# Laying the one-hot rows of a degree count with the tile index innermost instead of the node column

## The chip, the cores and the metric

The kernel runs on one core of one Trainium2 chip. Its time is the device time of that core in microseconds (us). The engines are named as in the profile: PE is TensorE (PEld its weight loads), DVE is VectorE, ACT is ScalarE, POOL is GpSimd, and SPq, POOLq and the like are the queues from which DMAs are issued.

## What is computed

Two layers of a graph network over 6250 nodes with 128 features and 106,250 edges. The first layer needs, for every node, its degree: the number of edges that end in it.

```python
def _L0_gnn_ref(x, edge_index, W, b):
    xw = x @ W
    ones = jnp.ones(dst.shape, dtype=x.dtype)
    deg = jax.ops.segment_sum(ones, dst, num_segments=n)
    dinv = jnp.where(deg > 0, jax.lax.rsqrt(deg), 0.0)
    norm = dinv[src] * dinv[dst]
    msg = xw[src] * norm[:, None]
    out = jax.ops.segment_sum(msg, dst, num_segments=n) + b
    return jax.nn.relu(out)
```

Around it, x is layer-normalised and passed through a relu, the layer is added to x, and a second layer (attention over the edges, a segment sum, a layer norm) is added again. The change touches only the computation of `deg`.

## The kernel before

The kernel is a sequence of blocks. In the first, the destination and source indices of the edges lie as 832 tiles of 128 edges, one edge per partition and one tile per column (`ET` = 832). The degree count works like this: a destination is split into `dhi`, the node divided by 64, and `dlo`, the node modulo 64. For each tile DVE makes two one-hot matrices, `ohhi` (128 edges by `HALVES` = 98 values) and `ohlo` (128 edges by `HALF` = 64 values), by comparing a row of counting numbers (`iota_h`) with the tile's column of `dhi` or `dlo`. PE then multiplies them, `ohlo` as weights (64 columns) and `ohhi` as the moving operand (98 columns), and accumulates all 832 products in one PSUM tile, `ps_deg` (the profile calls it `ps_sort`, whose memory it shares).

DVE makes the one-hots of `BATCH` = 16 tiles in one pair of instructions (L342 and L343). There are `SLOTS` = 2 buffers, so a round (`round(i)`) fills two slots, and there are 26 rounds, 52 slots. Before it fills a slot, DVE waits for `hot_used`, which PE raises when its 16 matmuls on that slot's earlier content are done; PE waits for `hot_lanes`, which DVE raises when the slot is full. Round 0 stands alone; rounds 1 to 13 are each followed by four `bn_stats` of x (L352), which wait for the load of x. Then DVE reduces `dst_rows` (L355, L356), waits for POOL's `moments` and ACT's square root, makes the scale of the layer norm (L361, L362), and goes on with rounds 14 to 25 without anything between them. After the last slot PE closes `ps_deg`, and `by_half` (L371), `deg` (L705), `dinv` (L377), `h` scaled by it (L381) and the store of the table `y_tab` follow. POOL's gathers from `y_tab` start the rest of the kernel.

The DVE comparison wants both 16-bit operands to be read with neighbouring elements side by side. `dhi` holds one value per tile, and in the layout `[slot, tile, column]` that value has to be repeated along the columns. So two copies (L324, L326) write every value twice, into `dhi_twice` and `dlo_twice`, and the comparison's innermost dimension is a pair of columns.

Meanwhile ACT runs `sum_below` (L683), the counts of edges by source bucket, from the moment `sbk` is ready (L334), then the normalisation `h` (L700), then the rest of `sum_below`. SP has issued all input loads at the start.

Of the kernel before, what the change touches and what calls it, by code (L numbers as in the profile page):

```python
# [4 lines left out]
F32, F16, BF16 = mybir.dt.float32, mybir.dt.float16, mybir.dt.bfloat16  # L5
I32, U16 = mybir.dt.int32, mybir.dt.uint16
ALU = mybir.AluOpType
ACT = mybir.ActivationFunctionType
# [3 lines left out]
P = 128  # L12
# [13 lines left out]
ET = BODIES * BODY  # L26
EG = BODIES * GROUPS
LAST_TILE, LAST_FILL = EDGES // P, EDGES % P
HALF, HALVES = P // 2, 2 * NB
BATCH, SLOTS = 16, 2  # L30
# [27 lines left out]
def build(nc, x_in, src_in, dst_in, dst_rows_in, w0_in, b0_in, wqkv_in, bqkv_in, gamma_in, beta_in,  # L58
# [6 lines left out]
    def sem(name):  # L65
        return ctx.enter_context(nc.semaphore(name))
# [7 lines left out]
    with ctx:  # L74
# [58 lines left out]
        with ExitStack() as c1, nc.Block() as block:  # L133
            def sb1(name, shape, dt=F32):
                return c1.enter_context(nc.sbuf_tensor(name, shape, dt))

            def ps1(name, shape):
# [3 lines left out]
            iota_h = sb1("iota_h", [P, 512], F16)  # L141
# [24 lines left out]
            dlo = sb1("dlo", [P, SORT_T], F16)  # L166
            dhi = sb1("dhi", [P, SORT_T], F16)
# [10 lines left out]
            tiles = sb1("tiles", [P, 2, NB])  # L178
# [11 lines left out]
            sort_v1 = sb1("sort_v1", [P, 2, SORTS, P], F16)  # L190
# [1 line left out]
            sort_hi = sb1("sort_hi", [P, 2, SORTS, max(WIDTH)], F16)  # L192

            flat_hi = sort_hi[:, :, :, :].rearrange("p a b c -> p (a b c)").bitcast(BF16)
            ohlo = flat_hi[:, 0:SLOTS * HALF * BATCH].rearrange("p (a b c) -> p a b c", a=SLOTS, b=BATCH)
            ohhi = flat_hi[:, SLOTS * HALF * BATCH:SLOTS * (HALF + HALVES) * BATCH].rearrange("p (a b c) -> p a b c", a=SLOTS, b=BATCH)
            twice_at = SLOTS * (HALF + HALVES) * BATCH
            dlo_twice, dhi_twice = (flat_hi[:, twice_at + n * 2 * ET:twice_at + (n + 1) * 2 * ET].bitcast(F16)
                                    .rearrange("p (t two) -> p t two", two=2) for n in range(2))
            tile_f, first_f = (flat_hi[:, n * 2 * SORT_T:(n + 1) * 2 * SORT_T].bitcast(F32) for n in range(2))  # L200
            b0_high = dhi[:, 0:2 * D].bitcast(BF16).rearrange("p (a b) -> p a b", a=2)
            b0_low = dlo[:, 0:4 * D].bitcast(F32).rearrange("p (a b) -> p a b", a=2)
# [9 lines left out]
            ps_row, ps_cnt, ps_deg = ps_sort[0][0], ps_sort[0][1], ps_sort[1][0]  # L212
# [3 lines left out]
            iota_ready, const_ready = sem("iota_ready"), sem("const_ready")  # L216
            ends_ready, rows_done = sem("ends_ready"), sem("rows_done")
            stats_done = sem("stats_done")
            shifted_ready, tiles_deg_done = sem("shifted_ready"), sem("tiles_deg_done")
            lanes_ready, deg_done = sem("lanes_ready"), sem("deg_done")  # L220
            hot_lanes, hot_used = sem("hot_lanes"), sem("hot_used")
            var_ready, std_done, norm_ready, h_done = sem("var_ready"), sem("std_done"), sem("norm_ready"), sem("h_done")
# [19 lines left out]
            def _(sp):  # L242
# [16 lines left out]
                sp.wait_ge(y_stored, 16 * Y_PARTS)  # L259


            in_twos = lambda t: t.rearrange("p k (c two) -> p k c two", two=2)
            every = lambda width: iota_h[:, 0:width].rearrange("p (c two) -> p c two", two=2)\
                .unsqueeze(1).to_broadcast([P, BATCH, width // 2, 2])
            each = lambda twice, tiles, width: twice[:, tiles, :].unsqueeze(2).to_broadcast([P, BATCH, width // 2, 2])

            @block.gpsimd
            def _(pool):
# [19 lines left out]
            def _(v):  # L288
# [32 lines left out]
                past = slice(LAST_TILE, LAST_TILE + 1)  # L321
                then(nc.vector.tensor_scalar(dlo[:, past], dlo[:, past], bad[:, :], None, ALU.add))
                nc.vector.memset(dlo[:, LAST_TILE + 1:ET], 2048.0).then_inc(lanes_ready, 1)
                nc.vector.tensor_copy(dhi_twice[:, :, :], dhi[:, 0:ET].unsqueeze(2).to_broadcast([P, ET, 2]))  # L324
                v.wait_ge(lanes_ready, 1)
                nc.vector.tensor_copy(dlo_twice[:, :, :], dlo[:, 0:ET].unsqueeze(2).to_broadcast([P, ET, 2])).then_inc(lanes_ready, 1)  # L326


                v.wait_ge(in_src, 16)
# [7 lines left out]
                def round(i):  # L337
                    for n in range(SLOTS):

                        v.wait_ge(hot_used, i * SLOTS + n + 1)  # L340
                        tiles = ds((i * SLOTS + n) * BATCH, BATCH)
                        nc.vector.tensor_tensor(in_twos(ohhi[:, n, :, :]), every(HALVES), each(dhi_twice, tiles, HALVES), ALU.is_equal)  # L342
                        nc.vector.tensor_tensor(in_twos(ohlo[:, n, :, :]), every(HALF), each(dlo_twice, tiles, HALF), ALU.is_equal).then_inc(hot_lanes, 1)  # L343

                v.wait_ge(lanes_ready, 2)
                round(0)
                with v.Fori(0, NODE_QUADS) as i:
                    round(i + 1)
                    v.wait_ge(in_x, 16)
                    part = ds(i * QUAD, QUAD)  # L350
                    for k in range(QUAD):
                        nc.vector.bn_stats(stats[:, part, :][:, k:k + 1, :], x[:, part, :][:, k:k + 1, :]).then_inc(stats_done, 1)  # L352
# [11 lines left out]
                with v.Fori(NODE_QUADS + 1, ROUNDS) as i:  # L364
                    round(i)
# [307 lines left out]
            def _(act):  # L673

                def sum_below(begin, end):

                    with act.Fori(begin, end) as i:
                        for n, unused in enumerate((tmp_f, away)):
                            b = i * 2 + n

                            act.wait_ge(below_ready, b + 1)
                            for part in range(2):
                                last = nc.scalar.activation(unused[:, PARTS[part]], sbk[:, PARTS[part]], ACT.Relu, bias=iota[:, ds(b + 1, 1)],  # L683
                                                            scale=-1.0, accum_out=below[:, part, ds(b + 2, 1)])
                            last.then_inc(below_ready, 1)
# [2 lines left out]
                act.wait_ge(const_ready, 1)  # L688

                nc.scalar.activation(warm[:, :], ones[:, 0:1], ACT.Sqrt)  # L690
                act.wait_ge(buckets_ready, 1)
                sum_below(0, EARLY)
                act.wait_ge(var_ready, 1)
# [3 lines left out]
                with act.Fori(0, NODE_QUADS) as n:  # L697
                    for k in range(QUAD):
                        j = n * QUAD + k
                        last = nc.scalar.activation(h[:, ds(j, 1), :], x[:, ds(j, 1), :], ACT.Relu, bias=nbias[:, ds(j, 1)],  # L700
                                                    scale=rstd[:, ds(j, 1)])
# [72 lines left out]
            def _(pe):  # L774
# [12 lines left out]
                with pe.Fori(0, ROUNDS) as i:  # L787
                    for n in range(SLOTS):
                        pe.wait_ge(hot_lanes, (i + 1) * SLOTS + n + 1)
                        for k in range(BATCH):  # L790
                            last = nc.tensor.matmul(ps_deg[0:HALF, 0:HALVES], ohlo[:, n, k, :], ohhi[:, n, k, :], start=False, stop=False)
                        last.then_inc(hot_used, 1)
                nc.tensor.matmul(ps_deg[0:HALF, 0:HALVES], zeros_h[:, 0:HALF], zeros_h[:, 0:HALVES], start=False, stop=True).then_inc(deg_done, 1)

# [2 lines left out]
                for n in range(2):  # L797
                    last = nc.tensor.matmul(ps_deg[:, HALVES:HALVES + NB], shifted[0:HALF, (1 - n) * HALF:(1 - n) * HALF + P],
                                            by_half[0:HALF, :].rearrange("p (j b) -> p j b", b=2)[:, :, n], start=n == 0, stop=n == 1)
# [3 lines left out]
                for n in range(2):  # L803
                    last = nc.tensor.matmul(ps_row[0:1, n * EG:(n + 1) * EG], ends_f[:, n:n + 1], ident[0:EG, 0:EG], start=True, stop=True)
# [42 lines left out]
                for part in range(2):  # L847
# [16 lines left out]
                    if part > 0:  # L864

                        pe.wait_ge(bk_ready, 2)
                        for g in range(ST // P):
                            c = g * P
                            last = nc.tensor.matmul(ps_sort[0][c // 512][0:1, c % 512:c % 512 + P], bk[:, 0, g:g + 1], ident[:, :],
                                                    start=True, stop=True)  # L870
# [3 lines left out]
                    for m in range(2):  # L874
                        last = nc.tensor.matmul(ps_sort[part][m][:, 0:w], zeros_h[:, 0:P], zeros_h[:, 0:w], start=False, stop=True)
# [4 lines left out]
        with ExitStack() as c3, nc.Block() as block:  # L880
            def sb3(name, shape, dt=F32):
                return c3.enter_context(nc.sbuf_tensor(name, shape, dt))
# [5 lines left out]
            a = sb3("a", [P, 2, QUAD, D])  # L888
# [674 lines left out]
```

## Time and profile before

| what | value |
|---|---|
| median of 3 runs | 2479.27 us (2478.63 to 2484.03) |
| the profiled execution | 2478.63 us, span of its trace 2476.8 us |
| mean granted TensorE clock | 0.83 |
| busy share of the span | DVE 72%, POOL 71%, PE 65%, ACT 43% |
| the degree count in the trace | first slot filled from 10.42 us, last matmul at 103.34 us |
| from 130 us on | the two gather loops and the final layer norm |

The profiled execution took 1.8 us more than its span; a time is compared with the execution's own 2478.63 us. Times of rows are us from the start of the span. A row of the timeline has the start, the duration, the engine, the line and operation, the output and its inputs, and how long the engine sat idle before it and for whom. Adjacent instructions may overlap by some tens of ns.

### The profile page before, as it was taken

How to read it: one execution, taken by the hardware profiler on the slowest of the kernel's cores; microseconds unless marked ns; L12 is line 12 of the kernel's file. 1: busy time of each engine (PE TensorE's matmuls, PEld its weight loads, DVE VectorE, ACT ScalarE, POOL GpSimd, SP SyncE). 2: the span in 40 equal slices, each digit the busy share in tenths (PEclk: the TensorE clock that was granted, in tenths of full speed). 3: DMA queues.
4: the chain of work that ended last, by engine and by line, in shares of the span. 5: the costliest groups of instructions: out<-in, count | busy, mean ns of one | idle time of the engine just before them, and what ended most of it. 6: DMA issues, size and time to landing. Idle time of an engine off the chain costs nothing. (4 is left out here: it accounts for less than half of the span.)

```text
span 2476.8 us, 39856 instructions
## 1 busy us (share of the span) xinstructions
PE 1603.1 (65%) x9620; PEld 1278.8 (52%) x9621; DVE 1781.5 (72%) x4809; ACT 1075.6 (43%) x3047; POOL 1758.9 (71%) x1772
## 2 busy tenths in 40 slices
PE   5433437777776877677786676676666666666661
PEld 4333435555454545455565565565565566565550
DVE  9988887666666876757776666666666666666667
ACT  8734438666767676767662111111111111111113
POOL 0077777777777777777735777777777777777765
PEclk8856668889898988988998878978888888978885
DMA  2111111111111111111114333333333333333341
GB/s 86 54 46 44 47 47 48 49 49 50 51 51 49 52 48 50 49 50 51 49 48 125 105 105 104 105 105 104 105 104 104 104 105 102 104 105 104 103 98 53
DMA packets 84223, 186.36 MB, mean 75 GB/s; under 512 B 27773, under 2 KB 41213, under 8 KB 84069
## 3 DMA queue, kind: packets, MB, share of 16 engines
q0 software_dynamic: 68096, 167.88, 24.9%
q1 hardware_dynamic: 16101, 18.19, 2.2%
q8 instruction: 9, 0.15, 0.0%
q14 instruction: 17, 0.14, 0.0%
HBM read 173.11 MB, written 12.85 MB: 75 GB/s over the span
## 5 line engine op out<-in xcount | busy, mean ns | idle before, releaser
L282 POOL DMA_INDIRECT rows<-y_tab,idx x832 | 868.5, 1044 | 308.3 <-issue 307.7
L1178 POOL DMA_INDIRECT kv_rows<-kv_tab,kv_idx x864 | 825.0, 955 | 274.5 <-issue 203.5
L1335 PE MATMUL ps_q<-q,hotT 128*128 x1744 | 314.2, 336 | 204.6 <-ACT hotT L1297 204.5
L760 ACT ACTIVATE sort_v<-sort_t,staged,minus 128x128 f16<-128x128 f16 x914 | 360.7, 480 | 150.0 <-PE ps_sort L857 148.4
L1335 PEld LDWEIGHTS ps_q<-q,hotT 128*128 128x128 f32 x1744 | 265.2, 233 | 258.4 <-issue 258.4
L599 DVE TENSOR_SCALAR sort_v<-iota_h,staged 128x128 f16<-128x128 f16 x748 | 248.0, 332 | 185.1 <-PE ps_sort L857 184.8
L815 PE MATMUL ps_sum<-rows,hot 128*128 128x128 f32 x1664 | 261.1, 323 | 175.9 <-DMA rows<-y_tab,idx 157.9
L857 PE MATMUL ps_sort<-sort_hi,sort_v 128*128 128x496 f16 x1662 | 362.4, 376 | 0.0
L815 PEld LDWEIGHTS ps_sum<-rows,hot 128*128 128x128 f32 x1664 | 250.6, 238 | 192.8 <-issue 146.4
L1201 DVE TENSOR_TENSOR prod<-ps_q,kv_rows 128x512 f32<-128x512 f32 x216 | 149.2, 691 | 272.2 <-DMA kv_rows<-kv_tab,kv_idx 272.2
L1313 ACT ACTIVATE msg<-attc 128x32 f32<-128x32 f32 x216 | 49.5, 229 | 662.2 <-DVE attc L1213 662.2
L1345 PE MATMUL ps_m<-msg,kv_hot 128*128 128x136 f32 x1728 | 305.3, 333 | 0.0
L752 ACT ACTIVATE sort_t<-iota_h,minus 128x128 f16<-128x128 f16 x831 | 250.9, 387 | 113.8 <-DVE minus L591 113.8
L815 PE MATMUL ps_more<-rows,more_hot 128*128 128x128 f32 x768 | 151.5, 378 | 209.7 <-DMA rows<-y_tab,idx 200.0
L1345 PEld LDWEIGHTS ps_m<-msg,kv_hot 128*128 128x128 f32 x1728 | 286.8, 243 | 0.0
L601 DVE TENSOR_SCALAR sort_hi<-iota_h,staged 128x496 f16<-128x496 f16 x831 | 285.3, 351 | 0.0
L1326 PE MATMUL ps_hT<-ident,kv_hot 128*128 128x128 f32 x876 | 156.1, 306 | 176.5 <-DVE kv_hot L1192 175.6
L1236 DVE TENSOR_TENSOR acc<-acc,ps_m 128x136 f32 x864 | 247.4, 286 | 22.5 <-PE ps_m L1345 21.3
L815 PEld LDWEIGHTS ps_more<-rows,more_hot 128*128 128x128 f32 x768 | 141.0, 283 | 225.0 <-issue 224.8
L857 PEld LDWEIGHTS ps_sort<-sort_hi,sort_v 128*128 128x128 f16 x1662 | 164.4, 99 | 175.2 <-issue 5.6
L1297 ACT ACTIVATE hotT<-ps_hT 128x512 f32<-128x512 f32 x218 | 130.1, 597 | 234.7 <-PE ps_hT L1326 234.7
L1326 PEld LDWEIGHTS ps_hT<-ident,kv_hot 128*128 128x128 f32 x876 | 109.8, 157 | 213.1 <-DVE kv_hot L1192 212.5
(234 smaller groups left out, 1856.0 us busy)
## 6 DMA issues: line engine op xcount, KB each, us to landing
kv_rows<-kv_tab,kv_idx POOLq DMA_INDIRECT x864, 2.7
rows<-y_tab,idx POOLq DMA_INDIRECT x832
kv_tab<-kv SPq DMA_DIRECT2D x12, 512.0 KB, 2.9
x<-x_in SPq DMA_DIRECT2D x1, 3328.0 KB, 13.8
out<-h SPq DMA_DIRECT2D x12, 256.0 KB, 2.0
y_tab<-h SPq DMA_DIRECT2D x1, 1088.0 KB, 6.5
y_tab<-h SPq DMA_DIRECT2D x1, 960.0 KB, 5.7
y_tab<-h SPq DMA_DIRECT2D x1, 704.0 KB, 4.1
```

The costliest lines, as they stand in the source:

```text
L282: pool.indirect_dma_start(out=rows[:, k * SPAN + n, :], out_offset=None, in_=y_tab, in_offset=bass.IndirectOffsetOnAxis(ap=idx[:, k, n:n + ...
L599: nc.vector.tensor_scalar(sort_v2[:, k % 2, m, :], iota_h[:, 0:P], staged[:, LO, c:c + 1], staged[:, V2, c:c + 1], ALU.is_equal, ALU.mult)
L601: last = nc.vector.tensor_scalar(sort_hi[:, k % 2, m, 0:WIDTH[part]], iota_h[:, 0:WIDTH[part]], staged[:, HI, c:c + 1], None, ALU.is_equal)
L752: last = nc.scalar.activation(sort_t[:, k % 2, m, :], iota_h[:, 0:P], ACT.Abs, bias=minus[:, LO, k * SORTS + m:k * SORTS + m + 1])
L760: last = nc.scalar.activation(to[:, k % 2, m, :], sort_t[:, k % 2, m, :], ACT.Relu, bias=staged[:, v, c:c + 1], scale=minus[:, v, c:c + 1])
L815: last = nc.tensor.matmul(ps[:, 0:D], hots[:, n, :], rows[:, k * SPAN + n, :], start=n == 0, stop=n == SPAN - 1)
L857: last = nc.tensor.matmul(ps[:, 0:w], values[:, k % 2, m, :], sort_hi[:, k % 2, m, 0:w], start=False, stop=False)
L1178: pool.indirect_dma_start(out=rows[:, u, k, :], out_offset=None, in_=kv_tab, in_offset=bass.IndirectOffsetOnAxis(ap=idx[:, u, k:k + 1], ax ...
L1236: nc.vector.tensor_tensor(acc[:, ds(b, 1), :], acc[:, ds(b, 1), :], ps_m[u % 2][k // 2][:, k % 2:k % 2 + 1, 0:MSG], ALU.add).then_inc(tile ...
L1326: last = nc.tensor.transpose(ps_hT[u % 2][:, k, :], hot[:, u, k, :], ident[:, :])
L1335: last = nc.tensor.matmul(ps_q[u % 2][:, k, :], hotT[:, u % 2, k, :], q[:, ds(buckets[k], 1), :], start=True, stop=True)
L1345: last = nc.tensor.matmul(ps_m[u % 2][k // 2][:, k % 2, 0:MSG], hot[:, u, k, :], msg[:, u, k, :], start=True, stop=True)
```

## The change

The one-hots are laid out as `[slot, column, tile]`: the 16 tiles lie innermost. A tile's column of `dhi` values is then read as it lies, 16 neighbours, and repeated over the columns by a step of zero, so the doubled copies are gone. The counting numbers in turn have to be repeated 16 times each: a new tile `iota_b` (128 partitions by 128 columns by 16), written once by ACT into memory that `sort_v1` uses later. PE reads one tile's one-hot with a step of 16 elements, 32 bytes, both for the weights and for the moving operand.

```diff
-            ohlo = flat_hi[:, 0:SLOTS * HALF * BATCH].rearrange("p (a b c) -> p a b c", a=SLOTS, b=BATCH)
-            ohhi = flat_hi[:, SLOTS * HALF * BATCH:SLOTS * (HALF + HALVES) * BATCH].rearrange("p (a b c) -> p a b c", a=SLOTS, b=BATCH)
-            twice_at = SLOTS * (HALF + HALVES) * BATCH
-            dlo_twice, dhi_twice = (flat_hi[:, twice_at + n * 2 * ET:twice_at + (n + 1) * 2 * ET].bitcast(F16)
-                                    .rearrange("p (t two) -> p t two", two=2) for n in range(2))
+            ohlo = flat_hi[:, 0:SLOTS * HALF * BATCH].rearrange("p (a b c) -> p a b c", a=SLOTS, b=HALF)
+            ohhi = flat_hi[:, SLOTS * HALF * BATCH:SLOTS * (HALF + HALVES) * BATCH].rearrange("p (a b c) -> p a b c", a=SLOTS, b=HALVES)
+            iota_b = sort_v1[:, :, :, :].rearrange("p a b c -> p (a b c)")[:, 0:P * BATCH].rearrange("p (a b) -> p a b", a=P)
...
-            in_twos = lambda t: t.rearrange("p k (c two) -> p k c two", two=2)
-            every = lambda width: iota_h[:, 0:width].rearrange("p (c two) -> p c two", two=2)\
-                .unsqueeze(1).to_broadcast([P, BATCH, width // 2, 2])
-            each = lambda twice, tiles, width: twice[:, tiles, :].unsqueeze(2).to_broadcast([P, BATCH, width // 2, 2])
+            every = lambda width: iota_b[:, 0:width, :]
+            each = lambda columns, tiles, width: columns[:, tiles].unsqueeze(1).to_broadcast([P, width, BATCH])
...
-                nc.vector.tensor_copy(dhi_twice[:, :, :], dhi[:, 0:ET].unsqueeze(2).to_broadcast([P, ET, 2]))
-                v.wait_ge(lanes_ready, 1)
-                nc.vector.tensor_copy(dlo_twice[:, :, :], dlo[:, 0:ET].unsqueeze(2).to_broadcast([P, ET, 2])).then_inc(lanes_ready, 1)
...
-                        nc.vector.tensor_tensor(in_twos(ohhi[:, n, :, :]), every(HALVES), each(dhi_twice, tiles, HALVES), ALU.is_equal)
-                        nc.vector.tensor_tensor(in_twos(ohlo[:, n, :, :]), every(HALF), each(dlo_twice, tiles, HALF), ALU.is_equal).then_inc(hot_lanes, 1)
-
-                v.wait_ge(lanes_ready, 2)
+                        nc.vector.tensor_tensor(ohhi[:, n, :, :], every(HALVES), each(dhi, tiles, HALVES), ALU.is_equal)
+                        nc.vector.tensor_tensor(ohlo[:, n, :, :], every(HALF), each(dlo, tiles, HALF), ALU.is_equal).then_inc(hot_lanes, 1)
+
+                v.wait_ge(lanes_ready, 1)
+                v.wait_ge(iota_b_ready, 1)
...
                 nc.scalar.activation(warm[:, :], ones[:, 0:1], ACT.Sqrt)
+                nc.scalar.activation(iota_b, iota_h[:, 0:P].unsqueeze(2).to_broadcast([P, P, BATCH]), ACT.Copy).then_inc(iota_b_ready, 1)
...
-                            last = nc.tensor.matmul(ps_deg[0:HALF, 0:HALVES], ohlo[:, n, k, :], ohhi[:, n, k, :], start=False, stop=False)
+                            last = nc.tensor.matmul(ps_deg[0:HALF, 0:HALVES], ohlo[:, n, :, k], ohhi[:, n, :, k], start=False, stop=False)
```

## Rows read from the trace of the kernel before

**Rows 1.** The page: span and busy time of each engine.
```profile
span 2476.8 us, 39856 instructions
PE 1603.1 (65%) x9620; PEld 1278.8 (52%) x9621; DVE 1781.5 (72%) x4809; ACT 1075.6 (43%) x3047; POOL 1758.9 (71%) x1772
```

**Rows 2.** Windows: length, busy us (instructions), clock, DMA share, GB/s.
```profile
0.00:104.00 104.00, 57.63 (x836) 49.45 (x837) 99.87 (x191) 84.77 (x255) 3.38 (x13) 0.85 0.15 51
130.00:1300.00 1170.00, 800.99 (x4364) 581.81 (x4365) 856.88 (x2476) 751.20 (x2059) 882.33 (x850) 0.83 0.19 49
```

**Rows 3.** Waits from 0 to 115 us: total us, times, longest us.
```profile
PE ps_sort L791 <- DVE sort_hi L343: 41.7, 44, 7.3
ACT deg L705 <- PE ps_sort L798: 7.8, 1, 7.8
DVE sort_hi L342 <- PE ps_sort L791: 0.5, 2, 0.3
```

**Rows 4.** Groups by line and form, 0 to 115 us: busy us, mean ns.
```profile
L791 PE MATMUL ps_sort<-sort_hi 128*64 128x98 bf16 x832 | 57.1, 232 | 41.7 <-DVE sort_hi L343 41.7
L342 DVE TENSOR_TENSOR sort_hi<-iota_h,sort_hi 128x1568 bf16<-128x1568 f16 x52 | 50.1, 963 | 0.6 <-PE ps_sort L791 0.5
L343 DVE TENSOR_TENSOR sort_hi<-iota_h,sort_hi 128x1024 bf16<-128x1024 f16 x52 | 35.4, 681 | 0.0
L381 DVE TENSOR_TENSOR h<-h,dinv 128x2560 f32<-128x2560 f32 x1 | 2.8, 2819 | 0.0
L710 ACT ACTIVATE acc<-h 128x2560 f32<-128x2560 f32 x1 | 2.3, 2337 | 0.9 <-DVE h L381 0.9
L381 DVE TENSOR_TENSOR h<-h,dinv 128x1920 f32<-128x1920 f32 x1 | 2.2, 2152 | 0.0
L710 ACT ACTIVATE acc<-h 128x1920 f32<-128x1920 f32 x1 | 1.8, 1803 | 0.7 <-DVE h L381 0.7
```

**Rows 5.** Timeline of DVE and ACT up to the first one-hots.
```profile
4.18 0.20 ACT L690 ACTIVATE warm<-ones 128x1 f32<-128x1 f32 x1 [2.10 <-DVE ident L312]
...
6.96 1.02 DVE L324 COPY sort_hi<-dhi 128x1664 f16<-128x1664 f16 x1
...
8.86 0.09 DVE L330 MEMSET src_c<- 128x32 int32 x1
...
10.42 0.97 DVE L342 TENSOR_TENSOR sort_hi<-iota_h,sort_hi 128x1568 bf16<-128x1568 f16 x1
10.76 0.66 ACT L683 ACTIVATE cols<-sbk,iota 128x440 f32<-128x440 f16 x1 [6.37 <-DVE sbk L334]
```

**Rows 6.** Timeline of PE: first burst; a burst at the lower, one at the higher clock.
```profile
12.05 3.00 PE L791 MATMUL ps_sort<-sort_hi 128*64 128x98 bf16 x32 [7.34 <-DVE sort_hi L343]
...
52.84 3.00 PE L791 MATMUL ps_sort<-sort_hi 128*64 128x98 bf16 x32 [0.74 <-DVE sort_hi L343]
56.58 3.00 PE L791 MATMUL ps_sort<-sort_hi 128*64 128x98 bf16 x32 [0.75 <-DVE sort_hi L343]
58.07 1.32 PEld L791 LDWEIGHTS ps_sort<-sort_hi 128*64 128x64 bf16 x16 [0.16 <-DVE sort_hi L343]
...
99.62 0.91 PE L791 MATMUL ps_sort<-sort_hi 128*64 128x98 bf16 x16 [0.58 <-DVE sort_hi L343]
101.11 0.91 PE L791 MATMUL ps_sort<-sort_hi 128*64 128x98 bf16 x16 [0.58 <-DVE sort_hi L343]
```

**Rows 7.** Windows with L791 alone: us, PE busy, PEld busy, clock, DMA.
```profile
20.00:30.00 10.00, 5.43 (x81) 4.60 (x80) 0.85 0.00 0
30.00:40.00 10.00, 6.40 (x95) 5.63 (x96) 0.80 0.00 0
40.00:50.00 10.00, 4.83 (x82) 4.09 (x80) 0.88 0.00 0
50.00:60.00 10.00, 8.09 (x88) 7.04 (x86) 0.50 0.00 0
60.00:70.00 10.00, 4.96 (x54) 4.44 (x55) 0.50 0.00 0
```

**Rows 8.** Timeline of PE: float32 matmuls at the higher and lower clock, strided ones.
```profile
1610.61 1.09 PE L1345 MATMUL ps_m<-msg,kv_hot 128*128 128x136 f32 x8
...
307.68 3.75 PE L815 MATMUL ps_sum<-rows,hot 128*128 128x128 f32 x16 [5.74 <-DMA rows<-y_tab,idx]
...
103.98 0.61 PE L798 MATMUL ps_sort<-by_half,shifted 64*128 64x49 f32 x4 [0.44 <-DVE by_half L371]
```

**Rows 9.** Timeline around the pause between rounds 13 and 14.
```profile
62.47 1.20 DVE L355 TENSOR_REDUCE ends_i<-rows 104x1 int32<-104x1024 int32 x1
...
66.42 0.98 DVE L342 TENSOR_TENSOR sort_hi<-iota_h,sort_hi 128x1568 bf16<-128x1568 f16 x1
66.61 2.80 ACT L700 ACTIVATE h<-x,nbias,rstd  x7 [1.08 <-DVE nbias L362]
```

**Rows 10.** Timeline: DVE's and ACT's last work of the count, and what follows.
```profile
96.59 0.19 ACT L683 ACTIVATION_READ_ACCUMULATOR cols<-sbk,iota  x1
...
103.34 0.20 PE L793 MATMUL ps_sort<-zeros_h 128*64 128x98 f16 x1
103.58 0.25 DVE L371 TENSOR_SCALAR by_half<-ps_sort 64x98 f32<-64x98 f32 x1 [0.62 <-PE ps_sort L793]
```

**Rows 11.** DMA issue and landing of x, and DVE's first use.
```profile
1.66 0.42 SPq L245 DMA_DIRECT2D x<-x_in  x1
x<-x_in SPq DMA_DIRECT2D x1, 3328.0 KB, 13.8
16.72 0.86 DVE L352 BATCH_NORM_STATS2 stats<-x  x4
```

More of the change, by code:

```diff
@@ L218, in build @@
             stats_done = sem("stats_done")
-            shifted_ready, tiles_deg_done = sem("shifted_ready"), sem("tiles_deg_done")
+            iota_b_ready, shifted_ready, tiles_deg_done = sem("iota_b_ready"), sem("shifted_ready"), sem("tiles_deg_done")
             lanes_ready, deg_done = sem("lanes_ready"), sem("deg_done")
```

## The prediction

> **What bounds the kernel now.** The page comes first, and its engine totals decide nothing here: DVE, POOL and PE are all busy for two thirds of the span [rows 1], but the change touches only the first 104 us of it. The windows come second. In that stretch DVE is busy for 99.87 of 104 us and PE for 57.63 [rows 2], so DVE sets its length. The waits say the same from the other side: PE waits 41.7 us in 44 pieces for DVE's one-hots, and DVE waits for PE twice, 0.5 us together [rows 3]. The reader is to see that the pair DVE and PE is a producer and a consumer with two buffers, and that the consumer has slack now. Nothing else reaches the end of the stretch: ACT is done at 96.8 us and then waits 7.8 us for PE's sums [rows 3, 10]. From by_half at 103.58 on, every step waits for the one before it (degree, its root, the scaled h, the stored table, the first gather), so a shift of the last degree matmul moves the rest of the kernel by as much.
>
> **The cycle to compare.** Without statistics between them, DVE fills a slot every 1.49 us (99.62 to 101.11) [rows 6]; with four bn_stats per round, a pair of slots takes 56.58 - 52.84 = 3.74 us [rows 6], 2 x 1.49 and about 0.77 for the bn_stats. PE's 16 matmuls of a slot take 0.91 us at the higher clock [rows 6], one about every (0.91 - 0.21) / 15 = 47 ns. At the lower clock level (granted 0.50 [rows 7], that is 1.2 GHz) two slots run together in 3.00 us; the second starts at 58.07, so its 16 take 1.51 us and one takes (1.51 - 0.29) / 15 = 81 ns, which is 98 columns at 0.83 ns [rows 6]. With p for the time per matmul, PE becomes the bound when 16p exceeds 1.49 us, p = 93 ns, in the 24 slots after the pause, and when 32p exceeds 3.74 us, p = 117 ns, in the 28 before it.
>
> **The change, part by part.**
> *Copies removed.* L324 starts at 6.96 and the memset behind L326 at 8.86 [rows 5]: 1.90 us less on DVE, and so on the path as far as DVE bounds it.
> *The new tile.* ACT's copies of 2560 and 1920 elements take 2337 and 1803 ns [rows 4], 0.834 ns per element and 200 ns fixed: 1.91 us for 2048 elements. ACT is free from 4.4 and would be done at 6.3; it idles there for 6.37 us until 10.76 [rows 5], and DVE needs the tile at 10.42 - 1.90 = 8.52. Cost nothing; without that idle time it would be 1.9 us on ACT, which has 7.8 us to spare at the end. The new wait on DVE holds 2.2 us after its release. The copy wants no table that L710 doesn't also use behind the same square root.
> *The comparisons.* 1568 elements take 963 ns and 1024 take 681 [rows 4]: 0.518 ns per element and 150 ns fixed; float32 operands take (2819 - 2152) / 640 = 1.04 ns per element [rows 4], so the 16-bit ones go at twice that rate. The new form has the same counts and types, and its innermost step is one in all three operands as before (rows of 16 for pairs). I take no change. Bounds: the fixed part could shrink a little (each 10 ns saved on 104 instructions is 1 us), and falling to the float32 rate would add 52 x 2592 x 0.52 ns = 70 us.
> *x.* DVE would reach its first bn_stats at 14.82, but x lands at 1.66 + 13.8 = 15.46 [rows 11]: 0.64 us of the gain goes there, if DVE is the bound.
> *PE's operands.* Here is the whole question. Neighbouring columns now lie 32 bytes apart instead of 2. No row shows a 16-bit matmul read so. From below: no cost, 47 and 81 ns. The float32 matmuls read 4 bytes per column: at the higher clock 8 records of 136 columns take 1.09 us, (1.09 - 0.33) / 7 = 108 ns each, 0.80 ns per column; at the lower, 16 of 128 columns take 3.75 us, 228 ns each, 1.78 ns per column [rows 8]. So a column that brings twice the bytes is paid at about twice the 16-bit price, and by bytes a strided column could be paid like one of these: 98 x 0.80 = 78 ns or 98 x 1.78 = 174 ns. The only strided row is L798, 49 float32 columns 8 bytes apart: 4 records in 0.61 us, (0.61 - 0.27) / 3 = 113 ns each, 2.3 ns per column [rows 8]; its 128 weight columns may set that, so it is the upper bound: 98 x 2.3 = 226 ns. Between these I take 1.67 ns per column in either clock, twice what a contiguous 16-bit column costs at the lower level and close to the float32 column there: p = 163 ns, S = 16p = 2.61 us per slot. It is a choice, not a reading.
>
> The Trainium skill (Advanced Engine Details and Errata, section SBUF Cachelines) says that SBUF is read in lines of 16 bytes, that at least two hits per line are needed to absorb the memory's latency, and that a new line per access is penalised. By it the new layout, a new line for each column, is slow, and the old, eight columns per line, is not; no row here shows it. The Vector Engine (DVE) Microarchitecture Reference of the Trainium skill (section 5.2) gives 1.71 to 1.76 ns per element for DVE with one operand hopping; taken over to PE as an estimate, 98 x 1.73 is 170 ns, and the sum below would be some 6 us higher.
>
> **The sum.** PE's first slot starts at 12.05 - 1.90 = 10.15 [rows 6]. With S = 2.61, the first 28 slots end at 10.15 + 73.1 = 83.2. DVE can fill slot 28 when PE has finished 26, at 78.0, and is done at 79.5; then come the last bn_stats (0.77), the pause (62.47 to 66.42, 3.95 us [rows 9]) and the fill of slot 29 (1.6): 85.8, PE idle for 2.6. The last 24 slots take 62.6: 148.4, against 103.34 now [rows 10]. That is +45.1 us. ACT is no hindrance: its work from 66.61 to 96.78 would then run from about 84.6 to 114.8. The profiled execution took 2478.63 us (0.64 below the median of the runs), so **2523.7 us**.
>
> **The rivals.**
> 1. *PE stays hidden (not slower).* If a strided column costs 0.8 ns in both clock states, p is about 80 ns, below 93: PE's slot takes 1.3 us of DVE's 1.49. Then -1.90 from the copies, +0.64 for x, +0.5 for PE's longer last slot (16 x 33 ns): -0.8 us, 2477.9. Without any cost it is -1.3 us, 2477.4. For it: the float32 rate at the higher clock [rows 8], and that at the lower clock PE already takes 81 ns per matmul and DVE waits for it only twice. Against it: the float32 rate at the lower clock. It holds up to p = 93 ns.
> 2. *The penalty follows the clock.* p = 82 ns at the higher and 163 at the lower level. The lower level covers about 3 + 4 + 2.4 + 20 us of 20 to 70 us by the granted clock, and PE's first burst has the same pace [rows 6, 7]; less the pause that is some 30 us, 8 rounds, each going from 3.74 to 5.22 us: +11.8, with the -0.8 above +11: about 2490. It could be up to 2500 if the lower level lasts longer.
> 3. *DVE's comparisons get quicker.* 5 us would need 50 ns on each of 104, a third of their fixed part; no row speaks for it. About 2473.
> 4. *Worse than my forecast.* p near the 226 ns of L798: S = 3.62, 28 slots to 111.5, slot 29 ready at 112.0, the end at 198.9, +95: 2574. Or the comparisons lose their rate, +70.
>
> **How the numbers follow.** A change of 0.2%, 5 us, is about what a measurement of this kernel can tell from none. The forecast (p from 140 to 195 ns) gets 0.48, rival 1 gets 0.30, rival 2 0.12, rival 3 0.03, rival 4 0.07. Slower is 0.48 + 0.12 + 0.07 = 0.67, same 0.30, faster 0.03. The forecast's own range: p = 140 gives S = 2.24, slot 29 at 76.1, the end at 129.9, 2505; p = 195 gives S = 3.12, 28 slots to 97.5, slot 29 at 99.0, the end at 173.9, 2549. The whole range has to reach over rival 1: 2477 to 2549 leaves out rivals 3 and 4.
>
> **What the next profile would show.** If I am right: the mean of L791's matmuls and weight loads and their spacing up (a slot's 16 in about 2.6 us), DVE idle for PE before L342 for some 45 us in place of 0.5, PE's wait for DVE nearly gone, L342 and L343 at 963 and 681 ns, by_half at about 149 us, and everything behind it shifted by one amount. Rival 1 shows by_half near 102.8 and PE's slots at 1.3 us; rival 2 shows slots of two lengths by granted clock; rival 3 shows shorter L342 and L343. I am wrong above all if the price of a 32-byte step on PE is not what I took: 10 ns of p are 52 x 0.16 = 8.3 us while PE is the bound, and nothing below 93 ns.

## The result and the profile after

The changed kernel is slower: 2536.05 us median of 4 runs (2533.03 to 2538.47) against 2480.84 us (2478.63 to 2484.03, 4 runs) for the kernel before, a ratio of 1.0225 with a 95% interval of 1.0212 to 1.0238, +55.2 us. The forecast was 2523.7 us with a range of 2477 to 2549.

The page and the windows of the changed kernel's profiled execution, to be read beside [rows 1, 2]:

```profile
span 2540.4 us, 39855 instructions
PE 1701.5 (67%) x9620; PEld 1383.2 (54%) x9621; DVE 1784.3 (70%) x4807; ACT 1078.2 (42%) x3048; POOL 1763.1 (69%) x1772
...
0.00:163.00 163.00, 150.69 (x835) 149.80 (x836) 102.16 (x189) 86.63 (x256) 3.41 (x13) 1.00 0.10 33
```

PE has 98 us more of busy time (1701.5 for 1603.1) with the same number of matmuls; the other engines are busy for within 5 us of what they were. The degree stage takes 163 us in place of 104, and PE, busy for 57.63 of the 104 us before, is now busy for 150.69 of 163: producer and consumer have changed places. The waits of the first 175 us say so:

```profile
DVE sort_hi L335 <- PE ps_sort L786: 54.1, 48, 1.9
ACT deg L700 <- PE ps_sort L793: 42.1, 1, 42.1
PE ps_sort L786 <- DVE sort_hi L336: 7.8, 2, 5.5
```

In [rows 3] PE waited 41.7 us for DVE and DVE 0.5 us for PE. Now DVE waits 54.1 us for PE, before 48 of the 52 slots. The groups by line and form of the same stretch, beside [rows 4]:

```profile
L786 PE MATMUL ps_sort<-sort_hi 128*64 128x98 bf16 x832 | 150.1, 360 | 7.8 <-DVE sort_hi L336 7.8
L786 PEld LDWEIGHTS ps_sort<-sort_hi 128*64 128x64 bf16 x832 | 149.4, 196 | 8.3 <-DVE sort_hi L336 8.3
L335 DVE TENSOR_TENSOR sort_hi<-sort_v,dhi 128x1568 bf16<-128x1568 f16 x52 | 50.7, 975 | 54.2 <-PE ps_sort L786 54.1
L336 DVE TENSOR_TENSOR sort_hi<-sort_v,dlo 128x1024 bf16<-128x1024 f16 x52 | 35.6, 684 | 0.0
L685 ACT ACTIVATE sort_v<-iota_h 128x2048 f16<-128x2048 f16 x1 | 1.9, 1893 | 0.0
```

DVE's instructions cost what they did (975 and 684 ns for 963 and 681). The price is on PE: 150.1 us for 832 matmuls are 180 ns each. The timeline, beside [rows 5, 9, 10], shows the start, the period, the pause and the end:

```profile
4.29 1.89 ACT L685 ACTIVATE sort_v<-iota_h 128x2048 f16<-128x2048 f16 x1
...
8.57 0.98 DVE L335 TENSOR_TENSOR sort_hi<-sort_v,dhi 128x1568 bf16<-128x1568 f16 x1
...
82.53 0.98 DVE L335 TENSOR_TENSOR sort_hi<-sort_v,dhi 128x1568 bf16<-128x1568 f16 x1 [0.52 <-PE ps_sort L786]
...
85.41 0.98 DVE L335 TENSOR_TENSOR sort_hi<-sort_v,dhi 128x1568 bf16<-128x1568 f16 x1 [1.30 <-PE ps_sort L786]
...
155.73 6.83 PE L786 MATMUL ps_sort<-sort_hi 128*64 128x98 bf16 x37
162.38 0.26 PE L788 MATMUL ps_sort<-zeros_h 128*64 128x98 f16 x1
162.68 0.25 DVE L365 TENSOR_SCALAR by_half<-ps_sort 64x98 f32<-64x98 f32 x1 [3.73 <-PE ps_sort L788]
163.08 1.05 PE L793 MATMUL ps_sort<-by_half,shifted 64*128 64x49 f32 x4 [0.44 <-DVE by_half L365]
```

The first one-hot starts at 8.57 instead of 10.42, so the two copies are gained, and PE starts on the first slot at 10.21 instead of 12.05. Then DVE starts a slot every 85.41 - 82.53 = 2.88 us, which is 16 x 180 ns, and by_half comes at 162.68 instead of 103.58: +59.1 us in the stage. The last 37 matmuls keep the pace, (6.83 - 0.36) / 36 = 180 ns, though DVE has nothing left to do in their second half (it waits 3.73 us before by_half), so the price is no collision with DVE's accesses. Everything behind it shifts: the first gather from 120.3 to 179.9 us (+59.6), the last of the first loop from 1241.1 to 1301.3 (+60.2), the first of the second loop from 1321.8 to 1381.2 (+59.4), the end of the span by +63.6.

### The profile page after: what moved, and what is told of

It reads as the page before. It is cut to its first block and busy times, and to the rows that moved or that the text cites. A ratio compares the mean times of both kernels' runs of the same rounds, so it can differ in the third digit from the quotient of the medians.

```text
span 2540.4 us, 39855 instructions
## 1 busy us (share of the span) xinstructions
PE 1701.5 (67%) x9620; PEld 1383.2 (54%) x9621; DVE 1784.3 (70%) x4807; ACT 1078.2 (42%) x3048; POOL 1763.1 (69%) x1772
```

## Experiments

All of them carry a small change in the gather loops behind the stage. Some waits there compare a semaphore with a value that is loaded from memory into a register. In the first four runs the register loads read the low 16 bits of each table entry; in the others the loads are as they were and the loaded values are masked. Each set has a control, which is the kernel before with that small change alone. The stage is judged by the start of by_half, since the gather loops behind it differ from program to program by several us where their code is the same.

**e0_before, the first control.**

```diff
+        ap = ap.bitcast(U16).rearrange("p (n two) -> p n two", two=2)[:, :, 0]
         return nc.values_load_multi_w_load_instructions(
```

> The kernel before with one line changed, as in every experiment here: the register loads of the loop tables read the low 16 bits of each entry instead of all 32. Every theory expects no difference from the kernel before: by_half at 103.6 us, a time within 0.3% of it. It is the control for the others.

Measured: by_half at 105.5 us, 1.9 us later than expected (0.7 us of it DVE's wait for x), and 2585.69 us in all, +104 us, where no difference was expected. The one line that was changed costs these 104 us, nearly all of them behind by_half, in the loops; how is open. The three runs beside it are read for their stage. Their totals are 2651.76 us (e1_hi_only), 2615.21 us (e2_lo_only) and 2603.76 us (e4_t4), 66, 30 and 18 us above this control, against 57.0, 14.9 and 4.4 us in the stage.

**e1_hi_only and e2_lo_only: one operand at a time.** The other operand keeps the layout of the kernel before, with its doubled copy.

```diff
...
-last = nc.tensor.matmul(ps_deg[0:HALF, 0:HALVES], ohlo[:, n, :, k], ohhi[:, n, :, k], start=False, stop=False)
+last = nc.tensor.matmul(ps_deg[0:HALF, 0:HALVES], ohlo[:, n, k, :], ohhi[:, n, :, k], start=False, stop=False)   # e1_hi_only
+last = nc.tensor.matmul(ps_deg[0:HALF, 0:HALVES], ohlo[:, n, :, k], ohhi[:, n, k, :], start=False, stop=False)   # e2_lo_only
```

> Only the moving operand (98 columns) has the 32-byte step; the weights (64 columns) lie contiguous again, with the doubled copy of dlo. Theory A (each operand is read on its own, a strided column costs 1.84 ns, and the longer of the two reads sets the pace: 98 x 1.84 = 180 ns): a slot stays at 2.88 us and by_half at about 163 us. Rival B (the two reads share a port and add up, 162 columns at 1.11 ns): about 109 ns for the moving columns plus the contiguous weights, 120 to 160 ns per matmul, by_half between 115 and 148 us. Rival C (only the weight load suffers): by_half at 103 us, PE hidden.

> Only the weights (64 columns) have the 32-byte step; the moving operand (98 columns) is contiguous, with the doubled copy of dhi. Theory A: 64 x 1.84 = 118 ns per matmul, 1.89 us per slot, just at the bound before the pause and 0.4 us per slot over it behind: by_half at about 112 to 114 us. Rival B: 71 ns of strided weights plus the contiguous moving columns (41 or 82), 112 to 153 ns, by_half between 112 and 140. Rival C: the weights set all of the 180 ns: by_half at about 163 us.

Groups of e1_hi_only, with the whole stage in them:

```profile
L794 PE MATMUL ps_sort<-sort_hi 128*64 128x98 bf16 x832 | 148.8, 358 | 8.8 <-DVE sort_hi L344 8.8
L794 PEld LDWEIGHTS ps_sort<-sort_hi 128*64 128x64 bf16 x832 | 126.2, 152 | 31.3 <-DVE sort_hi L344 9.4
```

The moving operand alone makes the whole loss: 148.8 us in place of 150.1 (179 ns for 180), by_half at 162.5 us. In e2_lo_only the weights alone make DVE wait too, by less. Two slots of its DVE timeline:

```profile
110.56 0.97 DVE L342 TENSOR_TENSOR sort_hi<-iota_h,sort_hi 128x1568 bf16<-128x1568 f16 x1 [0.47 <-PE ps_sort L793]
...
112.48 0.98 DVE L342 TENSOR_TENSOR sort_hi<-iota_h,sort_hi 128x1568 bf16<-128x1568 f16 x1 [0.35 <-PE ps_sort L793]
...
114.53 0.97 DVE L342 TENSOR_TENSOR sort_hi<-iota_h,sort_hi 128x1568 bf16<-128x1568 f16 x1 [0.47 <-PE ps_sort L793]
```

114.53 - 110.56 = 3.97 us for two slots are 124 ns per matmul, 1.94 ns for each of the 64 weight columns and not the 1.84 expected; by_half came at 120.4 us, later than the 112 to 114 that 118 ns would have given. So each operand is read on its own (theory A): 98 x 1.84 = 180 ns hides the 124 of the weights. Had the two reads added up (rival B), e1_hi_only could not have kept the full 180. Rival C (the weights make the whole loss) is out.

**e4_t4, f3_t8, f5_t2: the step.** The 16 tiles of a slot in groups of T tiles (T = 4, 8, 2), so that neighbouring columns lie 2T bytes apart. DVE's counts stay.

```diff
+    ohlo = flat_hi[...].rearrange("p (a g b c) -> p a g b c", a=SLOTS, g=BATCH // T, b=HALF)
+    every = lambda width: iota_b[:, 0:width, :].unsqueeze(1).to_broadcast([P, BATCH // T, width, T])
...
+    last = nc.tensor.matmul(..., ohlo[:, n, k // T, :, k % T], ohhi[:, n, k // T, :, k % T], ...)
```

> The 16 tiles of a slot lie in 4 groups of 4, and only the 4 tiles of a group are innermost: the step between columns is 8 bytes instead of 32, on both operands; no doubled copies; DVE's element counts are the same. Theory A1 (the price is for a new 16-byte line at every column, and two hits on a line are enough, as the Trainium skill's section SBUF Cachelines has it): full pace, 47 or 82 ns per matmul, PE hidden, by_half at about 102.5 us, the time 1 us below the kernel before. Rival D (each column brings its own 4-byte word, whatever the line): 80 ns or so, PE just hidden, by_half at about 103 us. Rival E (any step that is not contiguous costs the same): 180 ns, by_half at about 163 us. A price in proportion to the step would be 45 ns or more and look like A1.

> Tiles in groups of 8: a step of 16 bytes, half that of the change. Theory A1 (price per 16-byte line): still one line for every column, 180 ns, a slot in 2.88 us, by_half at 163 us, the same as with 32 bytes. If the price grows in proportion to the step (8 bytes 95 ns, 32 bytes 180 ns): about 120 to 125 ns and by_half near 118 us.

> Tiles in groups of 2: neighbouring columns lie 4 bytes apart for PE, DVE needs no doubled copies, iota_b has 256 columns. Theory A1 (1.85 ns for each 16-byte line that a read touches, on either operand by itself): 98 columns touch 25 lines, 45 ns, no more than the contiguous 47; PE hidden, by_half at 102.4 to 103.0 us, 1 us earlier than the control, which the total can hardly show. Rival D (each column pays for its own 4-byte word): about 80 ns at the higher clock, hidden too, but a slot's 16 matmuls take 1.3 us instead of 0.9. A rival by which steps of 8 bytes and less cost 0.95 ns per column: 93 ns, by_half near 109 us.

PE in e4_t4 (8 bytes): a burst at granted clock 0.50, one at 1.00.

```profile
42.68 3.12 PE L787 MATMUL ps_sort<-sort_hi 128*64 128x98 bf16 x32 [0.62 <-DVE sort_hi L337]
...
99.79 3.16 PE L787 MATMUL ps_sort<-sort_hi 128*64 128x98 bf16 x32 [0.25 <-DVE sort_hi L337]
```

In the second burst the second slot was full at 101.27 and its 16 matmuls ended at 102.95: (1.68 - 0.27) / 15 = 94 ns each, against 47 for contiguous columns at the same granted clock. The clock makes hardly a difference to the burst (3.12 and 3.16). By_half came at 109.9 us, 4.4 us later than its control. A1 as I had written it, full pace at two hits per line, is too kind; D, 80 ns, is nearer but also low.

The 93 ns at which the prediction has PE become the bound are passed by 1 ns, which would cost 24 slots x 16 x 1 ns = 0.4 us. The rows behind that burst show why it costs more:

```profile
DVE sort_hi L336 <- PE ps_sort L787: 3.9, 12, 0.4
...
101.57 0.98 DVE L336 TENSOR_TENSOR sort_hi<-sort_v,dhi 128x1568 bf16<-128x1568 f16 x1 [0.30 <-PE ps_sort L787]
102.46 0.68 DVE L337 TENSOR_TENSOR sort_hi<-sort_v,dlo 128x1024 bf16<-128x1024 f16 x1
...
103.20 3.17 PE L787 MATMUL ps_sort<-sort_hi 128*64 128x98 bf16 x32 [0.24 <-DVE sort_hi L337]
```

A buffer is refilled only when PE is done with it, and PE can go on with it only when it is full again. PE's 16 matmuls on the first buffer take 1.68 us (99.79 to 101.47), DVE starts the refill 0.10 later and takes 1.57 (to 103.14), and PE starts again 0.06 later: 1.68 + 0.10 + 1.57 + 0.06 = 3.41 us for two slots, which is the distance of the two bursts (99.79 to 103.20), while DVE alone needs 2.98. Neither engine is busy throughout: in each such round DVE waits 0.30 us and PE 0.24. The groups of f3_t8 (16 bytes) and f5_t2 (4 bytes):

```profile
L786 PE MATMUL ps_sort<-sort_hi 128*64 128x98 bf16 x832 | 147.5, 356 | 7.9 <-DVE sort_hi L336 7.9
```

```profile
L786 PE MATMUL ps_sort<-sort_hi 128*64 128x98 bf16 x832 | 60.3, 238 | 39.4 <-DVE sort_hi L336 39.3
```

With 16 bytes the price is that of 32: 177 ns, by_half at 160.2 us. With 4 bytes it is gone: 60.3 us for 832 matmuls against 60.9 in its control f0_before, 0.92 us for a slot's 16 at the higher clock (0.91 contiguous), and by_half at 104.5 (control 104.2), not at the 102.4 to 103.0 expected (see g2_t2_stats). In lines of 16 bytes: 98 columns touch 98 lines at 32 and at 16 bytes (180 and 177 ns), 49 at 8 bytes (94 ns), 25 at 4 bytes (46 ns by 1.84 each, no more than the contiguous 47). One price, 1.81 to 1.92 ns per line, or the contiguous pace where that is longer, covers all four, and a price in proportion to the step is out.

**f6_pitch20: not a power of two.**

```diff
...
+            PITCH = 20
...
+            ohhi = flat_hi[:, SLOTS * HALF * PITCH:SLOTS * (HALF + HALVES) * PITCH].rearrange("p (a b c) -> p a b c", a=SLOTS, b=HALVES)[:, :, :, 0:BATCH]
```

> The layout of the change with 20 instead of 16 places for each column, so a step of 40 bytes; DVE writes rows of 16 with gaps of 4. Theory A1: one line per column as before, 180 ns, by_half at 163 us. If the price came from columns that fall again and again into the same part of the memory because the step is a power of two, it would fall: below 130 ns, by_half below 125 us. DVE's one-hots should keep their 975 and 684 ns.

Measured: 148.0 us for the 832 matmuls (178 ns), by_half at 160.7 us, DVE at 976 and 686 ns. A step of 40 bytes costs what 32 does, so it isn't a matter of columns that fall into one part of the memory.

**f0_before and f0_after: the second pair of controls.**

```diff
-                    v.wait_ge(more_done, more + b + 1)
+                    v.wait_ge(more_done, (more + b + 1) & 8191)
```

> A second control: the kernel before with its register loads untouched, and the values of seven kinds of wait that come from loaded registers masked to 13 or 8 bits (one register operation more on each). By every theory the degree stage is as before (by_half at 103.6 us) and the whole time within 1% of it; it is what f0_after and f5_t2 are compared with.

> The changed kernel with the masked waits of f0_before, profiled once more. By every theory: p = 180 ns, by_half at 160 to 163 us, and a time 52 to 60 us above f0_before's 2484.5.

f0_before: 2484.47 us (2481.75 to 2487.68, 10 runs), ratio 1.0015 (1.0006 to 1.0025), by_half at 104.2 us. f0_after: 2549.36 us (4 runs), ratio 1.0290 (1.0273 to 1.0308), by_half at 162.7 us, 150.1 us of matmuls again. The stage repeats to 0.1 us. The total is 65 us above its control, where 52 to 60 were expected and the stage gives 58.5; the other 6 us arise in the loops behind, and why is open. f3_t8 (2547.71 us) and f6_pitch20 (2547.59 us, one run each) lie 63 us above the control with 56.0 and 56.5 us in the stage.

**g1_late and g3_late: is it clock cycles or time?** The changed kernel can't say, as PE is at the lower level through its whole stage (see the last section). Here only the last 16 slots have the 32-byte step.

```diff
-                with v.Fori(NODE_QUADS + 1, ROUNDS) as i:
+                with v.Fori(NODE_QUADS + 1, LATE) as i:        # LATE = 18, 4-byte step
                     round(i)
+                with v.Fori(LATE, ROUNDS) as i:                # 32-byte step
+                    round(i, False)
```

> Rounds 0 to 17 with a step of 4 bytes, as in f5_t2, and only the last 8 rounds (16 slots) with the 32 bytes of the change: PE comes into them from a stretch in which the granted clock is 1.00 and a slot's contiguous matmuls take 0.91 us. If a line costs a fixed 1.84 ns whatever the clock (theory A1): 16 slots at 2.85 in place of 1.49 us, by_half 22 us later than in f5_t2, at 126 to 127 us. If the 180 ns were 216 cycles of the lower clock (1.2 GHz), and PE was there all through the stage of the changed kernel: 90 ns at the higher clock, 1.45 us per slot, hidden, by_half at 104 to 105 us.

> g1_late again, with counting numbers of their own for the narrow rounds (a compact tile of 256 elements, written by ACT beside the other), so that DVE's operands lie side by side in both parts: L-numbers of the narrow one-hots at 970 and 690 ns again, and the slots of the first 18 rounds 1.49 us apart. At 80 us PE is then at the pace of the higher clock (a slot's 16 in 0.92 us), and the 16 slots with the 32-byte step follow. A fixed price per 16-byte line: 180 ns, 2.88 us per slot, by_half at 126 to 128 us. A price in cycles of the granted clock: 90 ns, hidden, by_half at 104 to 105 us.

g1_late missed its aim: by_half at 159.5 us, 2537.10 us in all (one run). To save a tile, its narrow rounds read the counting numbers in pairs out of the wide tile, pairs 32 bytes apart, and that slowed DVE:

```profile
L341 DVE TENSOR_TENSOR sort_hi<-sort_v,dhi 128x1568 bf16<-128x1568 f16 x36 | 56.9, 1582 | 0.1
...
L342 DVE TENSOR_TENSOR sort_hi<-sort_v,dlo 128x1024 bf16<-128x1024 f16 x36 | 38.7, 1076 | 0.0
```

(1582 - 1076) / 272 = 1.86 ns per pair, where the contiguous form takes 0.518 ns per element, 1.04 per pair: DVE pays the same 1.86 ns for a pair in a new line as PE does for a column. PE, less pressed, stayed at the lower clock's pace (1.51 us for 16) until the wide slots. With a compact tile for the narrow rounds, g3_late (2504.81 us, one run) does what was meant. PE's timeline, and windows before and behind the switch (length, PE busy, granted clock):

```profile
77.05 0.92 PE L799 MATMUL ps_sort<-sort_hi 128*64 128x98 bf16 x16 [0.57 <-DVE sort_hi L343]
78.53 11.76 PE L805 MATMUL ps_sort<-sort_hi 128*64 128x98 bf16 x64 [0.57 <-DVE sort_hi L346]
```

```profile
70.00:78.50 8.50, 5.32 (x94) 1.00 0.00 0
...
78.60:80.10 1.50, 1.50 (x9) 1.00 0.00 0
...
80.30:110.00 29.70, 29.70 (x167) 0.50 0.00 0
```

```profile
81.81 0.98 DVE L345 TENSOR_TENSOR sort_hi<-sort_v,dhi 128x1568 bf16<-128x1568 f16 x1 [1.84 <-PE ps_sort L805]
...
84.68 0.98 DVE L345 TENSOR_TENSOR sort_hi<-sort_v,dhi 128x1568 bf16<-128x1568 f16 x1 [1.30 <-PE ps_sort L805]
```

PE enters with 0.92 us per slot. The granted clock is 1.00 up to 80.1 us and 0.50 from 80.3 on, though the trace has PE busy all the time. In the 1.5 us at 1.00 the window counts nine strided matmuls, where the rival's 90 ns would have made it 16 or 17. The first wide slot, half of it at the higher level, runs from 78.53 to about 81.7 (DVE is released to start at 81.81): some 3.1 us with the last matmul's latency, no faster than the later ones at 2.88 (81.81 to 84.68); at the higher level the rival wanted 1.45 us. by_half comes at 124.9 us, 20.4 after f5_t2, against 22 expected. In f5_t2 DVE waited 1.9 us for the load of x and here not at all, so the 16 wide slots cost 22.3 us. The price is a time, not a number of the array's cycles. For the 32-byte step this rests on some nine matmuls at the higher level, for the 8-byte step on e4_t4's bursts at both.

**g2_t2_stats: the version that beats the stage.** f5_t2 with the statistics of x begun one round later.

```diff
                 round(0)
+                round(1)
                 with v.Fori(0, NODE_QUADS) as i:
-                    round(i + 1)
+                    round(i + 2)
...
```

> f5_t2 with the bn_stats of x begun one round later (after round 1), so that DVE does not wait for the load of x. In f5_t2 that wait took 1.9 us, as much as the two copies that went. Theory: DVE's wait for x is gone and by_half comes at 102.4 to 103 us, 1 to 1.9 us before the control's 104.2. The total can't show it: the gather loops behind differ by up to 9 us from program to program. If the wait for x were not what held f5_t2 back: by_half stays at 104.5.

f5_t2 had lost to the load of x what it had won by the copies, as this row of its waits says:

```profile
DVE stats L346 <- DMA x<-x_in: 1.9, 1, 1.9
```

In g2_t2_stats that row is gone and by_half is at 102.2 us, 2.0 us ahead of its control (104.2) and 1.4 us ahead of the kernel before. In the total it can't be seen: 2484.01 us (9 runs) for the control's 2484.47 (10 runs), ratio to the kernel before 1.0012 (1.0002 to 1.0022), the control's being 1.0015. f5_t2 itself took 2491.19 us (1.0035, 1.0021 to 1.0049), 6.7 us above the control with by_half only 0.3 later: from its first gather to den (L1371) it takes 2318.7 us, the control 2306.3, where the code is the same. What makes these loops differ is open.

## Why the prediction was right, and where it missed

**The bound changes sides: right.** It was read from the waits: PE had slack, but a limited one, and the change moves the cost from DVE to PE. The two steps that were to cost nothing did so: the new tile took 1.89 us (1.91 expected) and ended at 6.2 us, long before DVE's 8.57; DVE's one-hots kept their rate. The copies gave 1.85 us at the first one-hot (1.90 expected), and as the chain of PE's slots starts from there (10.21 instead of 12.05), they are in the end as well, only far outweighed. The time fell inside the stated range, which says little by itself: the range was drawn wide, to 2477, to hold rival 1 too.

**The price of a column: the term that was mis-sized.** "Between these I take 1.67 ns per column in either clock ... p = 163 ns, S = 16p = 2.61 us per slot." It measured 1.84 ns, 180 ns, 2.88 us. Of the 52 slots 50 are on the chain, 26 up to the refill of slot 28 and 24 behind slot 29: 50 x 0.27 = 13.5 us of the 14.0 between the +45.1 of the sum and the +59.1 of the stage. (The prediction's last sentence counts all 52.) The model around it holds: with 2.88 in place of 2.61, slot 28 is free at 10.15 + 26 x 2.88 = 85.0 and full at 86.5, slot 29 is full at 92.8 (93.3 measured), the end is 92.8 + 24 x 2.88 = 161.9 (162.4 measured). The choice had been argued from the bytes that a column brings, and e4_t4 shows that this was the wrong quantity. A column of 2 bytes costs 94 ns / 98 = 0.96 or 1.84 ns by how many of its neighbours share its line. That the sum came close is luck: twice the pace at the lower clock happens to lie near the price of a line.

**The 93 ns: a step that missed.** The prediction has PE hidden until 16p reaches DVE's 1.49 us. e4_t4 shows that the round trip of a buffer comes first, when PE's slot (15p + 0.27), the two handovers and the refill (together 1.73) exceed DVE's 2.98 us for two slots. From these rows I estimate p = (2.98 - 1.73 - 0.27) / 15 = 65 ns as the place where the loss begins, and 118 ns (32p = 15p + 2.00) as the one from which PE alone sets the pace, as the 124 ns of e2_lo_only do. The kernel before has it already: DVE's two waits for PE [rows 3] fall in rounds without bn_stats at the lower clock's 81 ns, below 93. One is this row, the other is at 69.73 us:

```profile
13.74 0.98 DVE L342 TENSOR_TENSOR sort_hi<-iota_h,sort_hi 128x1568 bf16<-128x1568 f16 x1 [0.26 <-PE ps_sort L791]
```

The forecast is not touched, as all of its p lie above 118; rival 1's condition is.

**The Trainium skill's rule.** That SBUF is read in lines of 16 bytes and each new one is penalised (Advanced Engine Details and Errata, section SBUF Cachelines) is what the traces agree with: 16, 32 and 40 bytes cost the same (177, 180, 178 ns), 8 bytes half, 4 bytes nothing. Its threshold, two hits on a line, holds only in part: with two hits PE takes 94 ns where contiguous columns take 47 at the higher clock; at the lower clock it takes (3.12 - 0.29) / 31 = 91 for 81, nearly absorbed. The Trainium skill's measurement for DVE (Vector Engine (DVE) Microarchitecture Reference, section 5.2), carried over as an estimate, had given 170 ns, nearer than my 163. Its 1.73 ns is the figure for one source that hops; the 1.76 that the prediction sets beside it belongs to two sources.

**The rivals.** Rival 1 (PE hidden) was out with the first row of waits. Of the steps tried only the 4-byte one keeps PE hidden; its condition, below 93 ns, was too kind, as said, and at its own 80 ns it would have lost some 2 us behind the pause, an estimate by the same terms (11 x 0.22 us). Rival 2 (the penalty follows the clock) fell by g3_late and by e4_t4's two bursts. Rival 3 (quicker comparisons) had nothing for it: 975 and 684 ns for 963 and 681. Rival 4's 2.3 ns per column from L798 was not reached; that row has a step of 8 bytes, which costs 0.96 ns in e4_t4, so its 128 weight columns are the likelier limit (argued, not tried).

**The total.** +55.2 us by the medians is 3.9 less than the stage's +59.1 and 8.4 less than the 63.6 between the two spans. The stage of the changed kernel was seen in two profiled executions, 162.7 us both times. So the gather loops gave some us back in the timed runs and took some in the profiled one; why is open.

## What to carry to other kernels

Before a layout is turned to please one engine, look at the other engine's step: what counts is how many 16-byte lines the read touches. On PE's operands each line took 1.8 to 1.9 ns here, at either clock, and that showed as soon as it came to more than the contiguous read (47 ns at the higher clock). Two 16-bit elements side by side were enough for DVE's fast rate, and four of them in one line for PE, so a small inner group (2 tiles, 4 bytes) served both without the doubled copies. A consumer with slack is a budget: write down up to which price it stays hidden before moving work to it. With two buffers that is not where its slot reaches the producer's (93 ns here) but where its slot, the refill and the handovers reach two of the producer's (about 65 ns).

## What the runs showed of the hardware besides

- The granted clock of the changed kernel's stage reads 1.00 throughout, but the contiguous matmul behind it takes 0.26 us and L793's four records 1.05 us, as in g3_late's stretch at a granted 0.50 (0.26 and 1.06), and not 0.20 and 0.61 as in [rows 8, 10]. Up to the first change that a trace records, the column did not show the level; [rows 6] have it too, a first burst at the lower pace (3.00 us for 32) where the window from 12 to 20 us reads 1.00.
- PE fell from the higher to the lower level while the trace had it busy without a break, 1.7 us after the strided reads began (g3_late).
- Register loads of 16-bit entries in place of 32-bit ones cost 104 us over the kernel's loops (e0_before, ratio 1.0419, 1.0389 to 1.0450).
